# Two attention layers and two mixtures of experts on one core: row buffers filled in 22 pieces, and a second attention with its own order on each engine

**Profile.** The page is one execution under the profiler, slowest core; times in us unless marked ns, Lnnn a source line. Parts: engine busy times, 40 slices in busy tenths (PEclk is TensorE's granted clock), DMA queues, the critical chain, the costliest instruction groups (busy, mean ns, idle before and its releaser), DMA issues.

```text
span 353.8 us, 4575 instructions
## 1 busy us (share of the span) xinstructions
PE 269.3 (76%) x1460; PEld 173.7 (49%) x1480; DVE 206.7 (58%) x530; ACT 141.9 (40%) x260; POOL 144.3 (41%) x172
## 2 busy tenths in 40 slices
PE   3639888999999897975729968968952967793991
PEld 1423344454454544643517745747631555672781
DVE  4716695576686556863824575365863335583582
ACT  1100044453456676408144544822521563141440
POOL 6364032131214240834447781453671001157674
PEclk9965589999999999998969998996997789678896
DMA  7799917047202204999941100000016000016000
GB/s 215 199 154 198 233 27 206 19 118 122 62 2 62 75 7 52 72 119 76 83 115 51 33 37 0 0 0 2 0 46 187 0 0 0 2 39 212 12 20 10
DMA packets 16151, 25.37 MB, mean 72 GB/s; under 512 B 2080, under 2 KB 12520, under 8 KB 15616
## 3 DMA queue, kind: packets, MB, share of 16 engines
q1 hardware_dynamic: 13312, 17.17, 27.7%
q10 hardware_dynamic: 1728, 6.29, 6.2%
q0 software_dynamic: 1088, 1.61, 1.4%
HBM read 21.30 MB, written 7.59 MB: 82 GB/s over the span
## 4 chain that ended last, share of the span: by engine, by line
PE 44%; DMA 19%; DVE 18%; POOL 7%; issue 5%; ACT 4%; SPq 1%; ACTq 0%; another core or an unknown queue 0%; DVEq 0%; POOLq 0%
PE psum L1175 39%; DMA late<-experts 11%; DVE negmax L1096 3%; DMA big<-qk_scratch 2%; POOL parts L598 2%; DMA row_blocks<-late,place_i 1%; DMA early<-row_blocks 1%; DMA late<-row_blocks 1%; PE psum L1285 1%; PE psum L1458 1%; PE psum L1218 1%; DMA late<-ctx_t 1%; DVE xn L985 1%; DVE stats L814 1%; POOL big L598 1%
## 5 line engine op out<-in xcount | busy, mean ns | idle before, releaser
L1175 PE MATMUL psum<-xs,ws 128*128 128x512 f32 x204 | 62.6, 447 | 0.0
L1096 DVE TENSOR_REDUCE negmax<-psum 128x4 f32<-128x1024 f32 x32 | 39.1, 1222 | 21.7 <-PE psum L1175 21.6
L1175 PEld LDWEIGHTS psum<-xs,ws 128*128 128x128 f32 x204 | 41.0, 206 | 8.5 <-issue 0.5
L719 ACT ACTIVATE early<-psum 128x1024 f32<-128x1024 f32 x32 | 32.7, 1023 | 30.7 <-PE psum L1175 30.6
L1175 PE MATMUL psum<-maskb,id 128*128 128x512 bf16 x115 | 39.5, 419 | 4.8 <-DVE negmax L1096 3.5
L1113 DVE TENSOR_TENSOR early<-early,psum 128x512 f32<-128x512 f32 x32 | 21.9, 684 | 36.0 <-ACT early L756 35.8
L598 POOL TENSOR_TENSOR parts<-early,parts 128x512 fp32r<-128x512 f32 x21 | 26.9, 1283 | 36.5 <-ACT parts L749 36.3
L1175 PE MATMUL psum<-big 32*128 32x256 f32 (+1 forms) x256 | 35.1, 355 | 6.3 <-DMA big<-qk_scratch 6.3
L1175 PEld LDWEIGHTS psum<-big 32*128 32x128 f32 (+1 forms) x256 | 21.0, 203 | 37.3 <-issue 30.0
L1175 PE MATMUL psum<-big,ws 128*128 (+1 forms) x124 | 26.1, 340 | 7.6 <-POOL big L598 6.9
L756 ACT ACTIVATE early<-psum 128x512 f32<-128x512 f32 x32 | 19.1, 597 | 28.1 <-PE psum L1175 28.0
(11 more groups left out here) (233 smaller groups left out, 482.3 us busy)
## 6 DMA issues: line engine op xcount, KB each, us to landing
late<-experts ACTq DMA_DIRECT2D x12, 512.0 KB, 3.8
big<-qk_scratch SPq DMA_DIRECT2D x24, 128.0 KB
row_blocks<-fill SPq DMA_DIRECT2D x2, 1452.0 KB, 35.2
qk_scratch<-parts SPq DMA_DIRECT2D x16, 128.0 KB, 2.8
big<-qk_scratch SPq DMA_DIRECT2D x16, 64.0 KB
early<-sel SPq DMA_DIRECT2D x2, 512.0 KB, 8.1
early<-row_blocks SPq DMA_DIRECT2D x1, 924.0 KB, 7.3
late<-row_blocks SPq DMA_DIRECT2D x1, 924.0 KB, 6.3
```

The source lines that it names most:

```text
L719: nc.scalar.activation(probs[:, t % 4, :, :, :], psum[:, b_bank(t):b_bank(t) + 2, :].rearrange("p r (k q) -> p r k q", k=QT), ACT.Exp).the ...
L1096: nc.vector.tensor_reduce(negmax[:, b % 2, :, :].rearrange("p t (r j) -> p r t j", r=2)[:, :, :, j], psum[:, bank:bank + 2, :].rearrange(" ...
L1175: return nc.tensor.matmul(o, w, r, start=start, stop=stop, skip_group_check=True)
```

**Old kernel.**

| what | us |
|---|---|
| median of 3 runs | 358.49 |
| the runs | 353.95, 358.49, 359.38 |
| the profiled execution, whole | 355.64 |
| its span, first to last instruction | 353.8 |
| PE busy | 269.3 (76%) |
| DVE busy | 206.7 (58%) |
| POOL busy | 144.3 (41%) |
| ACT busy | 141.9 (40%) |

**Task.**

```
x = x + attention0(layernorm(x), ctx)        # 16 heads of 8, rotary positions, mask
x = x + experts0(layernorm(x))               # 40 experts, best 6; 32 real ones: silu(x Wg) * (x Wu) Wd, summed with weights;
                                             # run as a dense network over all 32
x = x + attention1(layernorm(x), ctx)        # 1 head of 128, padding mask, values = ctx
x = x + skip + experts1(rms_norm(x))         # 8 experts, the nearest centroid alone: (a * silu(g)) @ down
```

**Change tried.** Three edits. (1) `fill` becomes a tensor of 128 rows in DRAM, and SP writes the buffers in 22 pieces of 128 rows, each as 16 runs of 8448 bytes, one piece in each of the units 0 to 10 and 16 to 26. (2) The steps of the first group's second attention lie one in a unit (odd numbers in `SECOND`), `rank` two units later (30 for 28), and all four row transfers follow the loop over units on POOL. The key projections of both groups (`k1proj`) are made in units 18 and 19, in rooms of their own. (3) `BESIDE_BLOCKS` holds one number for each engine. The steps from `yT` to `s1_` stand ahead of the first block; `pT_` is evicted by DVE, not ACT; the `out` transfers of the first group lie between POOL's steps rather than behind them. The register load of the block weights (`TENSOR_LOAD weight_i`) goes ahead of the last `down` for the first group and ahead of the first `xb0` for the second.

```diff
+SECOND = {"yT": 7, "norm2": 9, "xT3": 11, "q1": 13, "s1": 15, "s1_": 15, "pT": 17, "pT_": 17, "pv1": 19, "oproj1": 21,
+          "norm3": 23, "skip": 24, "xT4": 25, "dist": 27, "rank": 29}
+KEYS_AT = (5, 6)
+ENGINES = ("pe", "act", "dve", "pool")
...
-                  "oproj1": 8, "norm3": 9, "skip": 10, "xT4": 11, "dist": 12, "rank": 14, "rows0": 15,
+                  "oproj1": (3, 3, 1, 1), "xb1": (3, 3, 3, 3), "norm3": (3, 3, 3, 3), "skip": (4, 4, 4, 4), "xT4": (8, 8, 8, 8),
...
             for g in range(GROUPS):
-                sp.dma_start(row_blocks[g], fill.to_broadcast([BLOCKS * P, ROW])).then_inc(filled, 16)
+                for j in range(BLOCKS):
+                    sp.wait_ge(gates_done, UNITS * g + j + 1)
+                    sp.dma_start(row_blocks[g][P * j:P * (j + 1), :].rearrange("(a r) c -> a (r c)", a=16),
+                                 fill.rearrange("(a r) c -> a (r c)", a=16)).then_inc(filled[g], 16)
...
+            def rows_to_blocks(g):
+
+                pool.wait_ge(filled[g], 16 * BLOCKS)
+                pool.wait_ge(acc4_ready, g + 1)
+                pool.wait_ge(place_ready, g + 1)
+                for t in range(4):
+                    nc.gpsimd.indirect_dma_start(row_blocks[g], bass.IndirectOffsetOnAxis(ap=place_i[:, g, t:t + 1], axis=0),
                                                  row_tok[:, t, :], None).then_inc(rows_out, 16)
...
+            rows_to_blocks(0)
             for at in range(2 * (BLOCKS + 2)):
-                for name, b in block_tasks(0, at):
-                    late_task(name, b)
+                for name, b in block_tasks(0, "pool", at):
+                    if name == "rows":
+                        rows_to_blocks(1)
+                    else:
+                        late_task(name, b)
+                if at >= 7 and at % 2 == 1 and (at - 7) // 2 < BLOCKS:
+                    block_out(0, (at - 7) // 2)
...
-                elif name in ("dist", "rank"):
+                elif name == "dist":
 
                     act.wait_ge(shift_ready, b + 1)
-                    a = int(name != "dist")
-                    for t in range(QT):
+                    for t in range(4):
...
+                elif name == "pT_":
+                    nc.vector.tensor_copy(pT1[b][1], m.rearrange("p (k q) -> p k q", k=QT)).then_inc(misc_dve, 1)
...
+            for n in range(N_DENSE - DOWN_LAG, N_DENSE - 1):
+                down(n)
+            weight_at = weights_of(0)
+            down(N_DENSE - 1)
+
             for g in range(GROUPS):
-                weight_at = None
+                if g == 1:
+                    weight_at = weights_of(1)
```

More of the change, by code:

```diff
@@ L95 @@
     "ctx1": "dve", "ctxT": "act", "oproj": "dve", "xT2": "dve", "logits": "dve", "wT": "dve", "yT": "dve",
-    "k1proj": "act", "xT3": "act", "q1": "act", "s1": "act", "s1_": "act", "pT": "act", "pT_": "act", "pv1": "act",
+    "k1proj": "act", "xT3": "act", "q1": "act", "s1": "act", "s1_": "act", "pT": "act", "pT_": "dve", "pv1": "act",
     "oproj1": "dve", "xT4": "dve", "dist": "dve", "rank": "dve",
@@ L104 @@
         "route2": 9, "part0": 9, "part1": 10, "part2": 11, "wT": 13}
[L106 to L113, removed]
+SECOND = {"yT": 7, "norm2": 9, "xT3": 11, "q1": 13, "s1": 15, "s1_": 15, "pT": 17, "pT_": 17, "pv1": 19, "oproj1": 21,
+          "norm3": 23, "skip": 24, "xT4": 25, "dist": 27, "rank": 29}
+KEYS_AT = (5, 6)
+ENGINES = ("pe", "act", "dve", "pool")
+BESIDE_BLOCKS = ({"yT": (0, 0, 0, 0), "norm2": (0, 0, 0, 0), "xT3": (0, 0, 0, 0), "q1": (0, 0, 0, 0), "xb0": (0, 0, 0, 0),
+                  "s1": (0, 0, 0, 0), "s1_": (0, 0, 0, 0), "pT": (1, 0, 0, 0), "pT_": (2, 0, 0, 0), "pv1": (2, 1, 1, 1),
+                  "oproj1": (3, 3, 1, 1), "xb1": (3, 3, 3, 3), "norm3": (3, 3, 3, 3), "skip": (4, 4, 4, 4), "xT4": (8, 8, 8, 8),
+                  "dist": (10, 8, 10, 10), "rank": (12, 12, 12, 10), "xb2": (13, 13, 13, 13), "rows": (12, 12, 12, 12)},
+                 {"xb0": (0, 0, 0, 0), "xb1": (1, 1, 1, 1), "xb2": (3, 3, 3, 3)})
 def slot_tasks(s):
@@ L141, in unit_tasks, with block_tasks @@
         return [task for b in range(B) for task in tail_tasks(SLOTS + u, b)] if late else []
-    return [(name, 0) for name, at in SECOND.items() if at == 2 * u + late]
-def block_tasks(g, at):
-    return [(name, g if name.startswith("xb") else 1) for name, when in BESIDE_BLOCKS[g].items() if when == at]
+    return [("k1proj", b) for b in range(GROUPS) if KEYS_AT[b] == 2 * u + late] + [
+        (name, 0) for name, at in SECOND.items() if at == 2 * u + late]
+def block_tasks(g, engine, at):
+    k = ENGINES.index(engine)
+    return [(name, g if name.startswith("xb") else 1) for name, when in BESIDE_BLOCKS[g].items() if when[k] == at]
 def misc_index(task):
@@ L1426, in _ @@
                     misc_task(*task)
-            for n in range(N_DENSE - DOWN_LAG, N_DENSE):
-                down(n)
             def weights_of(g):
```

67 lines of the change are left out of this document (32 added, 35 removed).

**Predicted.** Fills slowing expert loads bound units 5 to 16, then four long PE waits, then a chain of dependences. Gains of 17.7 + 9.6 + 6.5 = 33.8 us gave 321.8 or 324.7, taken as 323, range 312 to 337.

**Effect.** Run time went down by 7.5%.

The changed kernel takes 330.89 us (median of 4 runs, 327.31 to 334.9); the kernel before, run beside it, 357.5 (353.95 to 359.38). The ratio is 0.9253, with a 95% interval of 0.9116 to 0.939: faster by 7.5%. The profiled execution took 327.31 us, its span 325.5.

A forecast was written before the change was run, and what follows sets the result against it.

The forecast's parts named there:

- rival A: Only the fill pieces pay; the second stages get new waits for the old; 337 us, chance 0.22.
- part 2: Units 16 to 31, one step in a unit: PE's long waits and the slow clock after them go; net 9.6 us.
- rivals A to E: Five other outcomes, at 337, 312, 340, 550 and 358 us, with chances 0.22, 0.09, 0.04, 0.02 and 0.03.
- D: Fill pieces: a piece's 16 runs are not spread over the transfer engines; about 200 us more, 550; chance 0.02.
- the end of part 2: From unit 30's `wb` to `yT`, with `rank` ahead of unit 31's products on DVE: 9.3 us, a cost of 3.5.
- Part 1: Silu of unit 5 to silu of unit 16: fills in pieces no longer hold up expert loads; 17.7 us gained.
- What would they take undisturbed?: Units 5 to 16 without fills: 25.5 to 30.2 us for 11 units, taken as 29.3, against 47.0 before.
- The cost booked at nothing for the pieces: Expert loads beside the pieces: even two pieces in a load's way, +5.6 us, stay hidden; 0 us.
- Term (c): Units 16 to 31: steps heavy on DVE or ACT still show a little, about 1 us for each of three; 3.0 us.
- The 4.2 us for the clock: Units 16 to 31: the slow clock in two 5 us windows after PE's waits goes with them; 4.2 us gained.
- Part 3: Second group's `yT` to `place_i`: own places on each engine gain 11.4 less 4.0 less 0.9; net 6.5 us.
- 4.0 coming back there: Second attention's chain: `xT4` behind two more blocks 1.9, an output addition on DVE 0.9, `dist` behind a product 1.2.

The follow-up runs named there:

- repeat: The changed kernel itself measured once more, nothing altered, as the measure for three kernels beside it; 330.73 us, ratio 0.9191 to the kernel before.
- the kernel with short runs: The changed kernel with its 22 pieces in the same places, each read as 128 runs of 1056 bytes in place of 16 of 8448; 333.8 us.
- the kernel with both edits: The changed kernel, with POOL waiting for the first group's `norm2` and `norm3`, and SP starting the expert loads of the first group's units; 328.03 us.
- the kernel with the later turnings: The changed kernel with `xT3` and `xT4` of the first group at places 12 and 26 in place of 11 and 25; 339.35 us.

**Why the prediction was right, and where it was off.**

The forecast was 323 us with a range of 312 to 337; 330.89 lies inside, 7.9 above the forecast. The range was wide: 312 to 333 by the bounds of the three parts (the prediction says 310, but 356.8 - 44.5 is 312.3), and further up to take in half of rival A. All three parts paid by the mechanisms named, part 2 only in part, and rivals A to E did not come: parts 2 and 3 give 12.2 us by the medians (343.06 - 330.89) and not A's 4, the loads are free of the fills, a piece lands in 2.4 us (far from the 9 at which D begins). Of the signs named for a right forecast four came near or as said (no load over 4.9 us, 9.95 us at the end of part 2, 38.9 to `place_i`, 11.5 to the turned rows). Three did not: silu 5 to silu 16 took 33 to 34.5 us and not 28 to 30, PE's waits of 3.26 and 2.79 stayed, and the full clock held in units 16 to 30 in one trace of the changed kernel but not in its repeat (0.66 from 230 to 235 us). The terms:

- **Part 1: 17.7 forecast, 12.6 in the profile, 13.8 by the pace of eight other traces** (47.0 - 33.2). The mis-sized term is "What would they take undisturbed?". I took 2.3 to 2.7 us a unit from units without the tail's heavy steps. What they missed was in the trace of before: its silu 6 to silu 7, which waits for no load, takes 4.8 us, with the two table loads. The normalization of the last batch, slow beside POOL, makes unit 5 long, and it lay under the wait for the load. POOL's splits, for which ACT now waits 6.6 us, are worth only the 1.3 us that came when the loads moved to SP. Undisturbed by fills the 11 units take 33.2 us, 3.0 each.
- **The cost booked at nothing for the pieces** was right: even 22 pieces in one burst left the pace at 33.2. So the rule that spoke against the edit (the Trainium skill, DMA: Bandwidth & Descriptors, section Bandwidth, which wants transfers of 1 MiB and more) did not decide here.
- **Part 2: 9.6 forecast, 6.8 in the profile**, and 3.6 to 5.4 in the traces of five other kernels with the same stage and in the repeat (63.4 to 65.1 us): below my lower end of 5 in four of the six. Term (c), 3.0 for waits that stay, was too low: 3.26 + 2.79 stayed for `norm2` and `norm3`. I gave `xT3` a unit of room and counted `norm2` at what DVE needs alone. Its row in the first group was 3.01 us long before the change and 4.00 after it, because POOL computed beside it. The trace of before showed the first of these lengths already. With the waits the clock fell in some traces: behind the first wait the kernel with short runs shows 0.66, the changed kernel 1.00 in both of its traces. The 4.2 us for the clock are so a term that comes in some executions only.

The windows behind the first wait, in the changed kernel and in the one with short runs:

```profile
202.00:207.00 5.00, 4.93 (x22) 3.64 (x24) 3.16 (x5) 2.38 (x4) 1.85 (x2) 1.00 0.09 27
```

```profile
207.00:212.00 5.00, 4.75 (x16) 3.32 (x15) 2.96 (x5) 1.69 (x3) 1.37 (x2) 0.66 0.08 23
```

- **The end of part 2** was right: 9.3 us from unit 30's `wb` to `yT` forecast, 9.95 measured (236.00 to 245.95), with DVE's `rank`, POOL's remainder (a wait of 1.02) and DVE's own of unit 31 (2.54) as the late ones.
- **Part 3: 6.5 forecast, 8.1 in the profile, 6.3 to 8.7 over the traces.** Up to `xT3` it gained 4.6 (10.6 became 6.0; I had 3.0 + 2.3 = 5.3), from there to `norm3` 3.7, where I had 6.1 less 0.9 for the clock, and behind `norm3` only 0.2 came back. I had 4.0 coming back there: `xT4` did wait 1.6 longer (271.82 to 274.72, before 300.46 to 301.72), but from there to the end of `place_i` it took 10.1 us and not 11.5. So the total came near by luck: 10.5 forecast and 8.3 measured up to `norm3`, 4.0 and 0.2 behind it, two misses that nearly cancel.
- **`place_i` to the turned rows** was 11.25 forecast and 11.5 measured. The `out` transfers on POOL cost nothing.

By the profile the sum is 28.3 and not 33.8, 5.5 us. The other 2.4 of the 7.9 are level: I set the forecast midway between profile and median, and the profiled execution of the changed kernel lies 3.6 us under its median.

**What to carry to other kernels.**

When a long wait is taken away, what it covered becomes the pace: price the stretch from units that have the same side work, not from the cleanest ones. Look at the length of the same instruction in a busy and in an idle place before giving it room in a schedule; if it differs, let the neighbour engine wait and see whether the length changes; such a short wait can be cheaper than more room. A transfer that nobody waits for can still be the bound, through the loads that run beside it.

**What the runs showed of the hardware.**

DVE's `tensor_scalar` on 128x128 float32 with both operands in SBUF, four in a row, took 1.11 us while POOL computed nothing and 2.06, 3.01 and 4.00 beside one, two and three of POOL's operations of 1.3 us; the profile shows this as DVE busy, never as waiting. Products with one operand in PSUM kept their 0.69 us in both cases. DVE's `rank` has two small `tensor_tensor`, both operands in SBUF, that take 0.16 and 0.19 us in the second group and 1.06 and 0.69 in the first, beside POOL; in the kernel with both edits, where POOL's operations come at other moments, the same two take 0.16 and 1.13.

The start of the dense stage varies by 9 us between traces of kernels that are alike up to there; what lies under it was not tried. In the kernel with the later turnings, the latest of them, the granted clock is 0.83 from 60 to 80 us, in the repeat 1.00, and PE waits 5.0 us in all for ACT's copies up to 145 us, in the repeat 1.1.
